# An attention and mixture-of-experts layer: Relu of every fourth expert tile on VectorE

**Profile.** One profiled execution on the slowest core, in us unless ns is written; L12 is line 12 of the kernel. 1 busy time (PEld: TensorE's weight loads), 2 busy tenths in 40 slices (PEclk: granted clock), 3 DMA queues, 4 the chain that ended last, 5 costly groups with the idle time before them and its releaser, 6 DMA issues.

```text
span 988.8 us, 21843 instructions
## 1 busy us (share of the span) xinstructions
PE 787.2 (80%) x7134; PEld 544.9 (55%) x7136; DVE 749.7 (76%) x2253; ACT 761.4 (77%) x1059; POOL 452.5 (46%) x608
## 2 busy tenths in 40 slices
PE   2866566589988999799999989978779878775763
PEld 2833232257766766576676767656557666532321
DVE  7688877379698685965868597775896967859796
ACT  2497877487886998988989987975968858778780
POOL 1024888624333788888745343442334324423230
PEclk8568887799999999999999999998989989887785
DMA  7800111144554777776766666564566645221021
GB/s 222 351 1 14 41 44 40 49 130 149 149 150 131 198 204 208 197 200 182 207 176 177 194 192 181 159 201 137 163 185 190 193 126 165 62 79 44 22 85 42
DMA packets 140848, 139.48 MB, mean 141 GB/s; under 512 B 36576, under 2 KB 98016, under 8 KB 140736
## 3 DMA queue, kind: packets, MB, share of 16 engines
q1 hardware_dynamic: 132096, 120.25, 43.4%
q0 software_dynamic: 8640, 17.84, 5.0%
HBM read 106.42 MB, written 31.60 MB: 140 GB/s over the span
## 4 chain that ended last, share of the span: by engine, by line
PE 39%; DVE 30%; POOL 16%; issue 7%; ACT 6%; DMA 1%; SPq 1%; DVEq 0%
POOL rows_in L518 9%; PE ps_y L637 8%; PE ps_misc L756 7%; PE ps_hid L768 7%; POOL probs L506 4%; PE ps_misc L645 4%; PE ps_score L622 4%; ACT probs L548 3%; PE ps_misc L697 2%; POOL rows_out L526 2%; PE ps_misc L750 2%; DVE xn_half L1134 2%; ACT probs L556 2%; DVE xn_half L1139 2%; PE ps_misc L715 2%
## 5 line engine op out<-in xcount | busy, mean ns | idle before, releaser
L548 ACT ACTIVATE probs<-ps_score 128x1024 f32<-128x1024 f32 x320 | 323.0, 1047 | 83.8 <-PE ps_score L622 83.5
L506 POOL TENSOR_SCALAR_AFFINE_SELECT probs<-probs 128x512 f32<-128x512 f32 (+1 forms) x320 | 180.8, 590 | 287.4 <-ACT probs L556 286.7
L556 ACT ACTIVATE probs<-probs 128x2048 f32<-128x2048 f32 (+1 forms) x128 | 301.9, 2358 | 1.8
L582 ACT ACTIVATE hT<-ps_hid,b_t 128x128 f32<-128x128 f32 x568 | 164.7, 392 | 93.9 <-PE ps_hid L768 93.9
L526 POOL DMA_INDIRECT rows_out<-o_row,o_idx x142 | 141.2, 995 | 189.2 <-DVE o_row L1094 171.4
L637 PE MATMUL ps_y<-probs,v_aug 128*32 128x512 f32 (+3 forms) x2048 | 184.6, 482 | 30.9 <-POOL probs L506 30.7
L768 PE MATMUL ps_hid<-xsT,w_t 128*128 128x128 f32 x1136 | 158.3, 284 | 5.7 <-ACT hT L582 5.1
L756 PE MATMUL ps_misc<-w_t,hT 128*128 128x128 f32 x1136 | 157.0, 283 | 3.6 <-DVE o_row L1090 3.6
L622 PE MATMUL ps_score<-qT,kT 64*128 64x512 bf16 (+3 forms) x1024 | 119.0, 314 | 43.0 <-ACT probs L548 41.4
L756 PEld LDWEIGHTS ps_misc<-w_t,hT 128*128 128x128 f32 x1136 | 149.2, 203 | 4.5 <-DVE o_row L1090 3.9
L768 PEld LDWEIGHTS ps_hid<-xsT,w_t 128*128 128x128 f32 x1136 | 144.7, 199 | 8.1 <-issue 7.8
(11 more groups left out here) (125 smaller groups left out, 978.0 us busy)
## 6 DMA issues: line engine op xcount, KB each, us to landing
w_t<-in_w1t SPq DMA_DIRECT2D x142, 256.0 KB
w_t<-in_w2t SPq DMA_DIRECT2D x142, 256.0 KB
rows_in<-probs SPq DMA_DIRECT2D x16, 585.0 KB, 7.9
xs<-rows_in SPq DMA_DIRECT2D x142, 65.0 KB, 3.2
b_t<-in_b SPq DMA_DIRECT2D x142, 64.0 KB
space<-rows_out SPq DMA_DIRECT2D x16, 512.0 KB, 4.5
x_res<-in_x SPq DMA_DIRECT2D x16, 256.0 KB, 3.8
out<-xn_half SPq DMA_DIRECT2D x16, 256.0 KB, 2.4
```

Source lines behind the costliest of these rows:

```text
L506: nc.gpsimd.affine_select(out=part, in_=part, compare_op=ALU.is_ge, fill=0.0, base=0, pattern=[[0, n] for n in part.shape[1:-1]] + [[1, P] ...
L548: nc.scalar.activation(probs[g % 2][:, k * SLOT:(k + 1) * SLOT], ps_score[(SLOTS * g + k) % 2][:, :], ACT.Tanh, scale=1.0 / (CAP * HD ** 0 ...
L556: nc.scalar.activation(v, v, ACT.Exp, scale=CAP).then_inc(exp_done, 1)
L582: last = nc.scalar.activation(hT[m % T_RING][:, c * P:(c + 1) * P], ps_hid[:, c * P:(c + 1) * P], ACT.Relu, bias=b1_t[m % B_RING][:, c:c + 1])
```

**Old kernel.**

| what | value |
|---|---|
| median of 3 runs | 990.7 us (990.41 to 990.83) |
| the profiled execution, time / span | 990.55 us / 988.8 us |
| PE busy in the span | 787.2 us, 80% |
| DVE busy | 749.7 us, 76% |
| ACT busy | 761.4 us, 77% |
| POOL busy | 452.5 us, 46% |
| ACT, Relu of the hidden tile (L582) | 568 operations, 164.7 us |
| ACT, tanh (L548) and exp (L556) | 323.0 and 301.9 us |
| first and last start of a Relu | 212.7 and 854.9 us |

**Computes.**

```python
xn = layernorm(x)
# attention
scores = tanh(einsum('bqhd,bkhd->bhqk', q, k) / sqrt(8) / 50) * 50
y = softmax(causal(scores)) @ v
attn = y @ w_o
# experts
logits = xn @ Wr.T + br
top_v, top_i = top_k(logits, 2); top_w = softmax(top_v)
h = relu(xn @ W1[e].T + b1[e])          # 512 wide, bias and Relu: the layer that the change touches
o = h @ W2[e].T + b2[e]
ffn = layer_norm(xn + sum(top_w * o)) * gamma + beta
out = x + attn + ffn
```

**Change tried.** Tiles with m % 4 == 3 (35 of 142) get bias and Relu from VectorE, as four tensor_scalar operations (add the bias, then max with 0) from PSUM to SBUF. In VectorE's program they stand right after its part of the same slot. ScalarE does the other tiles as before. The semaphore that counted emptied tiles is split in two, one for each engine.

```diff
+        def on_dve(m):
+            return m % 4 == 3
+
+        def hidden_done(m):
+            if on_dve(m):
+                return dve_hid, m // 4 + 1
+            return act_hid, m + 1 - (m + 1) // 4
...
@@ ScalarE
-                if not 0 <= m < NSLOT:
+                if not 0 <= m < NSLOT or on_dve(m):
                     return
...
-                last.then_inc(hid_free, 1)
+                last.then_inc(act_hid, 1)
...
@@ TensorE
-                    pe.wait_ge(hid_free, m + 1)
+                    pe.wait_ge(*hidden_done(m))
...
                     if m >= 1:
-                        pe.wait_ge(hid_free, m)
+                        pe.wait_ge(*hidden_done(m - 1))
...
@@ VectorE
+            def hidden(s):
+                m = s - H_LAG
+                if not 0 <= m < NSLOT or not on_dve(m):
+                    return
+                dve.wait_ge(hid_full, m + 1)
+                for c in range(FC):
+                    last = V.tensor_scalar(hT[m % T_RING][:, c * P:(c + 1) * P], ps_hid[:, c * P:(c + 1) * P],
+                                           b1_t[m % B_RING][:, c:c + 1], 0.0, ALU.add, ALU.max)
+                last.then_inc(dve_hid, 1)
...
                 elif part == "slot":
                     slot(item)
+                    hidden(*a)
```

More of the change, by code:

```diff
@@ L331, in build_program @@
         w2_loaded = [sem(f"w2_loaded{i}") for i in range(W_RING)]
-        hid_full, hid_free = sem("hid_full"), sem("hid_free")
+        hid_full, act_hid, dve_hid = sem("hid_full"), sem("act_hid"), sem("dve_hid")
         o_ready = sem("o_ready")
```

**After the run.** The edit cost 2.0% of the run time.

| kernel | median, us | ratio to before, 95% interval |
|---|---|---|
| before | 990.77 (990.41 to 991.11, 4 runs) | 1 |
| with the change | 1009.87 (1006.97 to 1014.08, 4 runs) | 1.0196 (1.0159 to 1.0233) |

The change costs 19.1 us, or 1.6 to 2.3%. The profiled execution with the change took 1006.97 us, with a span of 1005.2 us: 16.4 us above the span before. The experiments ran on other chips, where the kernel before had medians of 995.3 and 995.1 us and spread from 987 to 1000 us; so their ratios are compared, not their microseconds.

What follows compares the result with a forecast made beforehand. No single engine was taken to bound the expert tiles (about 212 to 861 us). From 990.7 us, minus 4 for ScalarE's relief up to 600 us, plus 6 for later VectorE work, gave about 993 us, range 984 to 1002.

Steps and rivals of the forecast that it cites:

- The direction: Whole kernel: slower by over 0.2% had a chance of 0.48, within 0.2% 0.22, faster by over 0.2% 0.30.
- the price of a tile: Four Relus of one tile: 1.14 us on ScalarE, about 1.12 us on VectorE, which hardly waits for their matmuls.
- The amount moved: 35 of 142 tiles: about 40 us off ScalarE and about 39 us onto VectorE.
- a gain of 4 us up to 600 us: Expert tiles up to 600 us: ScalarE is relieved where VectorE has room, gaining 4 us.
- the early tiles: Moved tiles up to 600 us, where VectorE was taken to have room; no cost was counted for them.
- one row, 22.6 us: Expert tiles before the change: TensorE waited 22.6 us for VectorE to give back banks.
- The relief: Up to 600 us: a quarter of TensorE's 5.1 us Relu wait, 1.3 us, and earlier tanh and exp; 4 us gained.
- The late tiles: From 600 to 860 us: some 14 tiles add 16 us on VectorE, four tenths on the path, costing 6 us.
- The wait in line: At moved tiles: the next tile's first layer can wait behind a long run of VectorE work; no size given.

Runs made afterwards that it cites:

- Work and wait together: Kernel before, ScalarE doing every tile, plus four extra VectorE operations at the 35 tiles; VectorE waits for the first layer, TensorE for them: 1010.36 us, ratio 1.0144.

**Why the prediction was wrong.**

The forecast was 993 us, in a range of 984 to 1002; 1009.9 us came.

**What held.** The direction (slower was the likeliest of the three) held. So did the price of a tile: four operations on VectorE take 1.12 us by the trace with the change, as estimated, and VectorE sat idle for 0.1 us in all before them. There is luck in it: the estimate took 0.28 us for one operation, from another kind; one of these takes 0.34 us, and only their overlap in a row brings four to 1.12. The amount moved was right too: 39.3 us onto VectorE, 40.9 us off ScalarE's Relus (164.7 to 123.8).

**Main cause.** The measured outcome comes mostly from the added VectorE time itself, which makes VectorE hand banks back late. With four equal operations added on VectorE at these 35 tiles, ScalarE unchanged and nobody waiting for them, the kernel was 1.28% slower (0.93 to 1.63), 12.7 us, where the change cost 1.96% (1.59 to 2.33). About a third of each added microsecond (12.7 of 38.1) comes out at the end. The traces show where: from the last exp ahead of the first moved Relu to the end, TensorE was busy 649.7 us with the change and 650.3 without, and its waits for VectorE grew from 73.2 to 97.4 us (with the added operations alone, to 91.8).

**The step that failed: a gain of 4 us up to 600 us, because VectorE had room and ScalarE was relieved.** The prediction read room from a share of busy time, 73 us in 100, and let the early tiles cost nothing. The extra work at only the 17 early tiles cost 0.51% (0.24 to 0.78), 5.1 us. TensorE and VectorE hand two banks back and forth: between 200 and 870 us of the kernel before, VectorE waited 172 times for TensorE, 138.3 us in all, and TensorE 56.7 us for VectorE. So most of VectorE's idle time lies where it has nothing to work on yet, and not where a bank is due. Of these 56.7 us the prediction saw one row, 22.6 us. One place shows how dear a tile can be: a Relu of 1.13 us at 228 us, a following operation that met GpSimd and took 2.20 in place of 1.35 us, a gap of 1.94 us on TensorE, and then eight matmuls at 1.91 in place of 1.06 us. By the middle of the run, step 37 of 64, the changed kernel was 11.2 us late, 9.9 of them since the first moved tile.

**The relief.** The 4 us of gain rested on tanh and exp starting earlier. With the Relus of the 35 tiles left out altogether the time was 0.9982 of before (0.9957 to 1.0007): 1.8 us by the middle, and 4 us is at the edge of the interval. So this term was likely too large, and isn't refuted. ScalarE was busy 90 us of 100 in the middle, yet its saved time became waiting for scores: 118.6 us in place of 83.5. A busy share near TensorE's own had been taken as a sign that it helped to set the pace.

**The late tiles.** The prediction let 14 tiles from 600 us on cost 6 us, four tenths of 16 us. The extra work at only the 18 tiles of the second half, from 525 us on, cost 6.3 us (0.63%, 0.38 to 0.87), which is 0.35 of the 18.0 us that those operations took there. This term was sized well.

**The wait in line.** The prediction named it, the next tile's first layer waiting behind a long run of VectorE work, and gave it no number. With that wait but one tiny operation in place of the Relu, the kernel took 1.0030 of before (1.0000 to 1.0060). It is real at the most by 6 us and no main cause, though TensorE's wait for VectorE's Relu is the most visible new line with the change, 12.8 us.

**The sum.** The parts as measured one by one, 1.8 us of gain and 5.1, 6.3 and 3.0 us of loss, give 12.6 us of loss, or about 1003 us on the forecast's base of 990.7. The early tiles at their true price alone would have left the forecast within its range; the rest of the miss is in what stays open.

**What stays open.** Work and wait together gave 1.44% (0.96 to 1.92), the change 1.96% (1.59 to 2.33), though it has the relief on top. The intervals overlap, and the change was timed on another chip than the rest. Some 5 to 7 us may belong to a part not tried by itself. One candidate is the real Relu's reads from PSUM. Another is that relief and added work meet: at 228 us of the changed kernel the collision with GpSimd came with an earlier exp as well as with the Relu on VectorE, while in the kernel with the added work alone the same VectorE operation took 1.11 us, TensorE's gap was 0.96 us, and the lag grew there by 1.2 us and not by 3.7. No run settles it. The added work that stood in for the Relu went from SBUF to SBUF and was itself slowed by GpSimd at times, so its 12.7 us need not be exactly the real Relu's.

**What to carry to other kernels.**

Where two engines pass a small number of buffers back and forth, an engine that is busy 73% has no 27% to give away: move a piece of work to it only after asking what stands right behind that piece in its program and who waits for that. A relief is worth something only if somebody waited for the relieved engine; between 200 and 870 us, where the Relus run, TensorE waited 10.4 us for ScalarE and 56.7 us for VectorE before the change, and that was a better guide than ScalarE's 90%. Add up all rows of such waits, not the largest alone. And a large new line in the list of waits may be an old lag at a new place: an added 10.1 us wait of this kind cost 3 us.

**What the runs showed of the hardware.**

- The same VectorE operation (tensor_scalar, 128x128 f32) from SBUF to SBUF had a median of 280 ns and a longest of 1085 ns; from PSUM to SBUF it had 343 ns and a longest of 351. At 484.4 us of the kernel with the added work alone, four of the former took 2.48 us over a GpSimd operation:

```profile
484.42 2.48 DVE L1111 TENSOR_SCALAR scratch<-ident,gb 128x128 f32<-128x128 f32 x4
485.02 1.60 POOL L515 TENSOR_SCALAR_AFFINE_SELECT probs<-probs 128x512 f32<-128x512 f32 x3
```

That agrees with the Trainium skill ("SBUF — State Buffer", section "Who interferes with whom"), by which some VectorE operations on SBUF and GpSimd take a shared pair of ports in turns. The Relu from PSUM was not slowed: at 605.92 us of the changed kernel four took 1.12 us with a GpSimd operation beside them from 606.43 us on. But it moved another operation into a collision at 229 us. In total the collisions cost VectorE nothing that shows, as its busy time grew by 32.4 us, less than the 39.3 us of the Relus.
- The changed kernel spreads over 7.1 us from run to run (1006.97 to 1014.08), the kernel before over 0.7 us on the same chip, but over 12.3 us on another (987.37 to 999.67). With the extra work at the early or the late tiles alone, the runs lay in two groups, 994.9 to 998.3 and 1002.0 to 1004.4 us, with none between. What sets this was not tried.
